# Expert layer with W1's blocks as the stationary operand, W1 staged by ScalarE, and earlier signs for the weights

### What does this kernel compute?

```python
xn = (xt - mu) * jax.lax.rsqrt(var + LN_EPS)
xe = xn[None, :, :] * ln_g[:, None, :] + ln_b[:, None, :]
h = jax.nn.gelu(jnp.einsum('end,edh->enh', xe, W1) + b1[:, None, :], approximate=False)
y = jnp.einsum('enh,ehd->end', h, W2) + b2[:, None, :]
...
out = (weights[:, :, None] * sel).sum(axis=1)
```

### What was edited?

`hidden` now makes the hidden units come out already turned: a 128x128 block of W1 is the stationary operand, and the turned rows (128 columns) move. `turn_hidden`, its PSUM tile and ScalarE's copies are gone, and `output` follows one slot behind instead of two. ScalarE copies the slot's whole W1 (128x2048) into one of two fixed buffers one slot ahead (`stage_w1`). The bias b1 lies along the partitions now, so it is loaded in one small DMA instead of eight that broadcast 512 KB each. SyncE signs expert e-1 after it has issued the loads of expert e. The pads follow the first step of the table.

```diff
-        b1 = sb(nc, ctx, "e_b1", [P, EXPERTS, HID])
+        b1 = sb(nc, ctx, "e_b1", [P, EXPERTS, HC])
...
-        h = [sb(nc, ctx, f"e_h{q}", [P, HID]) for q in range(2)]
+        w1_now = [sb(nc, ctx, f"e_w1_now{q}", [P, H2 * HID]) for q in range(2)]
...
+            sp.dma_start(b1[:], a["ffn_b1"]).then_inc(w_ok, 16)
             for e in range(EXPERTS):
...
-                sp.dma_start(b1[:, e, :], a["ffn_b1"][e].unsqueeze(0).to_broadcast([P, HID])).then_inc(expert_in[e], 16)
...
-            for e in range(EXPERTS):
-                sp.wait_ge(expert_in[e], START + 64)
-                sp.sem_inc(ready, 1)
+                if e:
+                    sp.wait_ge(expert_in[e - 1], START + 48)
+                    sp.sem_inc(ready, 1)
+            sp.wait_ge(expert_in[EXPERTS - 1], START + 48)
+            sp.sem_inc(ready, 1)
...
                     if n == 0:
-                        pe.wait_ge(ready, no + (START + 1))
+                        pe.wait_ge(staged, START + 2 * i + j + 1)
...
-                    for k in range(H2):
-                        last = nc.tensor.matmul(h_ps[:, 2 * q + n, :], xT[q][:, k, :],
-                                                w1[:, e, k * HID + n * 512:k * HID + (n + 1) * 512].rearrange("p e n -> p (e n)"),
-                                                start=(k == 0), stop=(k == H2 - 1))
+                    for c in range(4):
+                        for k in range(H2):
+                            at_w = k * HID + (4 * n + c) * P
+                            last = nc.tensor.matmul(h_ps[:, 2 * q + n, c * P:(c + 1) * P],
+                                                    w1_now[q][:, at_w:at_w + P], xT[q][:, k, :],
+                                                    start=(k == 0), stop=(k == H2 - 1))
                     last.then_inc(h_mm[q], 1)
...
-            steps(pe, ((turn_rows, 1), (hidden(0), 0), (turn_hidden(0), -1), (hidden(1), 0), (turn_hidden(1), -1), (output, -2)))
+            steps(pe, ((turn_rows, 1), (hidden(0), 0), (hidden(1), 0), (output, -1)))
...
-            act.wait_ge(step_ok, START + TABLES)
+            act.wait_ge(step_ok, START + 1)
             for e in range(EXPERTS):
                 first = act.value_load(pad_at[0:1, e:e + 1], min_val=0, max_val=EXPERTS * REGION - P)
                 act.dma_start(t["xd"][bass.ds(first, P), :], pad[:]).then_inc(padded, 16)
             act.wait_ge(padded, START + 16 * (2 + EXPERTS))
+            act.wait_ge(step_ok, START + TABLES)
...
+            def stage_w1(i, j):
+                q, s = j % 2, 2 * i + j
+                no = expert_no(act, i, j)
+                act.wait_ge(ready, no + (START + 1))
+                if begun(i, j - 2):
+                    act.wait_ge(h_mm[q], START + 2 * (i + j // 2))
+                nc.scalar.activation(w1_now[q][:], w1[:, bass.ds(no, 1), :].rearrange("p e n -> p (e n)"), ACT.Copy).then_inc(staged, 1)
...
-            steps(act, ((load, 2), (scale, -3), (copy_turned(0), -1), (gelu(0), 0), (copy_turned(1), -1), (gelu(1), 0)))
+            steps(act, ((load, 2), (stage_w1, 1), (scale, -2), (gelu(0), 0), (gelu(1), 0)))
...
-                    nc.vector.tensor_tensor(h[q][:, n * 512:(n + 1) * 512], h_ps[:, 2 * q + n, :],
-                                            b1[:, e, n * 512:(n + 1) * 512].rearrange("p e n -> p (e n)"),
+                    nc.vector.tensor_tensor(hT[q][:, 4 * n:4 * n + 4, :], h_ps[:, 2 * q + n, :].rearrange("p (c n) -> p c n", n=P),
+                                            b1[:, e, 4 * n:4 * n + 4].rearrange("p e c -> p (e c)").unsqueeze(2).to_broadcast([P, 4, P]),
                                             ALU.add).then_inc(biased[q], 1)
...
-            steps(dve, ((gain, 1), (bias, 0), (output, -2)))
+            steps(dve, ((gain, 1), (bias, 0), (output, -1)))
```

More of the change, by code:

```diff
@@ L2305, in stage_experts @@
         h_ps = ps(nc, ctx, "e_h_ps", [P, 4, 512])
-        hT_ps = ps(nc, ctx, "e_hT_ps", [P, 2, 512])
         y_ps = ps(nc, ctx, "e_y_ps", [P, 512])
-        w_ok, b2_ok, x_mm, x_ok, hT_mm, hT_ok, y_mm, y_ok = sems(nc, ctx, "e", "w_ok b2_ok x_mm x_ok hT_mm hT_ok y_mm y_ok")
+        w_ok, x_mm, x_ok, y_mm, y_ok, staged = sems(nc, ctx, "e", "w_ok x_mm x_ok y_mm y_ok staged")
         consts, step_ok, pad_ok, padded, ready, meta_ok, weight_ok, wy_ok, at_ok, settled, added, token_ok = sems(
@@ L2398, in run @@
                     q, u = j % 2, i + j // 2
-                    no = expert_no(pe, i, j)
-                    e = bass.ds(no, 1)
                     if n == 0:
-                        pe.wait_ge(ready, no + (START + 1))
+                        pe.wait_ge(staged, START + 2 * i + j + 1)
                     pe.wait_ge(x_ok, START + 2 * (2 * i + j) + 2)
@@ L2405, in run @@
                         pe.wait_ge(biased[q], START + 2 * u + n - 1)
-                    for k in range(H2):
-                        last = nc.tensor.matmul(h_ps[:, 2 * q + n, :], xT[q][:, k, :],
-                                                w1[:, e, k * HID + n * 512:k * HID + (n + 1) * 512].rearrange("p e n -> p (e n)"),
-                                                start=(k == 0), stop=(k == H2 - 1))
-                    last.then_inc(h_mm[q], 1)
[L2411 to L2422, removed]
+                    for c in range(4):
[4 more added lines that the diff above has]
+                                                    start=(k == 0), stop=(k == H2 - 1))
+                    last.then_inc(h_mm[q], 1)
                 return run
@@ L2426, in output @@
                 e = expert(pe, i, j)
-                pe.wait_ge(hT_ok, START + 2 * (2 * i + j) + 2)
+                pe.wait_ge(gelu_ok[j % 2], START + 2 * (i + j // 2) + 2)
                 pe.wait_ge(y_ok, START + 2 * i + j)
@@ L2432, in output @@
                 last.then_inc(y_mm, 1)
-            pe.wait_ge(w_ok, START + 32)
+            pe.wait_ge(w_ok, START + 48)
             pe.wait_ge(step_ok, START + TABLES)
-            steps(pe, ((turn_rows, 1), (hidden(0), 0), (turn_hidden(0), -1), (hidden(1), 0), (turn_hidden(1), -1), (output, -2)))
+            steps(pe, ((turn_rows, 1), (hidden(0), 0), (hidden(1), 0), (output, -1)))
         @block.scalar
@@ L2460, in run @@
                     act.wait_ge(biased[q], START + 2 * (i + j // 2) + n + 1)
-                    half = h[q][:, n * 512:(n + 1) * 512]
+                    half = hT[q][:, 4 * n:4 * n + 4, :].rearrange("p c n -> p (c n)")
                     nc.scalar.activation(half, half, ACT.Gelu).then_inc(gelu_ok[q], 1)
[L2463 to L2471, removed]
                 return run
@@ L2536, in bias @@
                     if begun(i, j - 2):
-                        dve.wait_ge(hT_mm, START + 2 * (2 * i + j) + n - 3)
-                    nc.vector.tensor_tensor(h[q][:, n * 512:(n + 1) * 512], h_ps[:, 2 * q + n, :],
-                                            b1[:, e, n * 512:(n + 1) * 512].rearrange("p e n -> p (e n)"),
+                        dve.wait_ge(y_mm, START + 2 * i + j - 1)
+                    nc.vector.tensor_tensor(hT[q][:, 4 * n:4 * n + 4, :], h_ps[:, 2 * q + n, :].rearrange("p (c n) -> p c n", n=P),
+                                            b1[:, e, 4 * n:4 * n + 4].rearrange("p e c -> p (e c)").unsqueeze(2).to_broadcast([P, 4, P]),
                                             ALU.add).then_inc(biased[q], 1)
@@ L2548, in output @@
                 nc.vector.tensor_tensor(y[q][:], y_ps[:, 0:D], b2[:, e, :].rearrange("p e n -> p (e n)"), ALU.add).then_inc(y_ok, 1)
-            dve.wait_ge(w_ok, START + 32)
-            steps(dve, ((gain, 1), (bias, 0), (output, -2)))
+            dve.wait_ge(w_ok, START + 48)
+            steps(dve, ((gain, 1), (bias, 0), (output, -1)))
 SCRATCH = {
@@ L2629 @@
     feed["ffn_ln"] = np.concatenate([f["ln_g"].reshape(EXPERTS, H2, P), f["ln_b"].reshape(EXPERTS, H2, P)], 1).transpose(2, 0, 1)
-    for n in ("W1", "W2", "b1", "b2"):
+    feed["ffn_b1"] = f["b1"].reshape(EXPERTS, HC, P).transpose(2, 0, 1)
+    for n in ("W1", "W2", "b2"):
         feed["ffn_" + n] = f[n]
```

### What does the profiler show before the change?

One profiled execution on the slowest core, in us unless ns is written; L12 is line 12 of the kernel. 1 busy time (PEld: TensorE's weight loads), 2 busy tenths in 40 slices (PEclk: granted clock), 3 DMA queues, 4 the chain that ended last, 5 costly groups with the idle time before them and its releaser, 6 DMA issues. The chain is left out here.

```text
span 4164.7 us, 76617 instructions
## 1 busy us (share of the span) xinstructions
PE 3298.4 (79%) x17378; PEld 2203.3 (53%) x17379; DVE 2871.5 (69%) x5793; ACT 2095.9 (50%) x4438; POOL 1770.1 (43%) x1977
## 2 busy tenths in 40 slices
PE   7884247878878787788872788988886299999998
PEld 5663125555555554455551555555554166666666
DVE  5667749999999899999984667667674133333333
ACT  4555447887777787887761323323222133333333
POOL 0000647776777676666771133333333022222222
PEclk9996569999999999999996899999998699999999
DMA  2223234444445454445476121211211722222221
GB/s 82 72 88 117 65 91 120 122 124 118 123 120 125 120 124 113 121 122 116 120 119 167 27 61 47 71 52 55 67 40 36 240 33 33 33 33 33 33 33 28
DMA packets 383505, 358.70 MB, mean 86 GB/s; under 512 B 169267, under 2 KB 342965, under 8 KB 382948
## 3 DMA queue, kind: packets, MB, share of 16 engines
q1 hardware_dynamic: 297524, 178.07, 17.2%
q0 software_dynamic: 68944, 161.55, 16.3%
q10 hardware_dynamic: 16704, 15.45, 1.4%
HBM read 281.34 MB, written 73.61 MB: 85 GB/s over the span
## 5 line engine op out<-in xcount | busy, mean ns | idle before, releaser
L782 POOL DMA_INDIRECT g_got<-t_table,g_idx x896 | 1005.9, 1123 | 267.4 <-issue 248.4
L926 PE MATMUL g_acc_ps<-g_got,g_sel 128*128 128x260 f32 x1792 | 482.9, 417 | 183.0 <-DVE g_got L1371 139.8
L926 PEld LDWEIGHTS g_acc_ps<-g_got,g_sel 128*128 128x128 f32 x1792 | 361.4, 207 | 296.5 <-issue 230.2
L1314 DVE TENSOR_TENSOR_SCAN m_h<-m_decay,m_state,m_drive 128x448 f32<-128x448 f32 x448 | 504.2, 1167 | 10.5 <-issue 3.5
L2407 PE MATMUL e_h_ps<-e_w,e_xT 128*128 x848 | 400.7, 595 | 31.1 <-SPq L2357 30.7
L2430 PE MATMUL e_y_ps<-e_w,e_hT 128*128 x1696 | 383.8, 379 | 0.8 <-DVE e_y L2548 0.8
L865 PE MATMUL m_y_ps<-m_hc,m_ident 128*128 128x448 f32 x896 | 379.3, 545 | 1.0 <-DVE m_hc L1322 1.0
L2430 PEld LDWEIGHTS e_y_ps<-e_w,e_hT 128*128 128x128 f32 x1696 | 314.1, 190 | 39.6 <-issue 1.4
L2377 POOL COPY e_at<-e_who 128x1 int32 (+1 forms) x106 | 19.2, 181 | 666.4 <-ACT e_wy L2480 661.8
L1061 ACT ACTIVATE m_decay<-m_dt,m_a_neg 128x448 f32<-128x448 f32 x448 | 273.3, 659 | 48.6 <-issue 18.7
L2548 DVE TENSOR_TENSOR e_y<-e_y_ps,e_b 128x256 f32<-128x256 f32 x106 | 45.0, 425 | 324.5 <-PE e_y_ps L2430 324.5
(11 more groups left out here) (447 smaller groups left out, 7086.9 us busy)
## 6 DMA issues: line engine op xcount, KB each, us to landing
g_target<-in_targets SPq DMA_DIRECT2D x448, 128.0 KB
e_w<-in_ffn_W SPq DMA_DIRECT2D x16, 1024.0 KB, 10.0
g_got<-t_table,g_idx POOLq DMA_INDIRECT x896
e_rows<-t_xd ACTq DMA_DIRECT2D x106, 130.0 KB, 2.1
g_idx<-in_edges SPq DMA_DIRECT2D x448, 2.0 KB
t_table<-p_tab SPq DMA_DIRECT2D x14, 462.0 KB, 4.5
p_x<-in_xT SPq DMA_DIRECT2D x14, 448.0 KB, 5.0
t_xnT<-p_xn SPq DMA_DIRECT2D x14, 448.0 KB, 2.6
```

The lines of the kernel that those rows point to most:

```text
L782: nc.gpsimd.indirect_dma_start(out=got[:, q, m, :], out_offset=None, in_=t["table"], in_offset=bass.IndirectOffsetOnAxis(ap=idx[:, q, m, 0 ...
L926: last = nc.tensor.matmul(acc_ps[:, b, 0:D + HEADS], sel[:, s % 2, b * PAIR + m, :], got[:, q, b * PAIR + m, 0:D + HEADS], start=(m == 0), ...
L1314: nc.vector.tensor_tensor_scan(h_t[:, k, :], decay[s % 2][:, k, :], drive[:, k, :], state[:, k, s:s + 1], ALU.mult, ALU.add).then_inc(scan ...
```

### What were the times without the change?

| what | value |
|---|---|
| median of 3 runs | 4156.77 us (4153.17 to 4161.37) |
| profiled execution | 4166.57 us, span 4164.7 us |
| TensorE busy over the span | 3298.4 us (79%) |
| 3240 to 3303 us: granted clock, DMA share | 0.50, 1.00 |
| 3600 to 4000 us: TensorE busy, granted clock | 400.00 of 400.00 us, 1.00 |
| 3600 to 4000 us: VectorE, ScalarE, GpSimd busy | 153.69, 136.98, 97.19 us |
| Gelu on ScalarE, 128x512 from SBUF | 626 ns each |
| copy on ScalarE, 128x512 from PSUM (`e_hT`) | 588 ns each |
| end of the chain in this stage: `e_h_ps`, `e_y_ps`, `e_hT_ps`, `e_x_ps` | 38.0%, 37.2%, 9.5%, 2.4% of 3200 to 4165 us |

### What did the forecast say?

The prediction took TensorE, busy without a gap, to bound the experts. Slots -75, start -35 and DMA sharing +4 summed to -106 us, so 4051 us, between 4025 and 4082.

### Did it help?

| | median | range |
|---|---|---|
| before | 4154.97 us (4 runs) | 4146.23 to 4161.37 |
| after | 4043.28 us (4 runs) | 4039.45 to 4046.97 |

The account below looks back on a forecast made before the run.

Parts of the forecast that it names:

- the turns at 0.87 us: Experts' slot on TensorE: removing eight turns of the hidden blocks takes 0.87 us off a slot of 7.99 us.
- the pitch of the short records: New first product, 32 records: 0.109 us each makes 3.49 us, 0.117 us makes 3.74 us, against 3.44 us before.
- 75 us saved in all: Experts' steady state: 106 slots of 7.17 to 7.42 us save 60 to 87 us, taken as 75.
- the first product keeps its columns: First product on TensorE: 16 x 128 columns replace 4 x 512, with 32 records and weight loads in place of 8.
- The load that was feared not to hide: First product: unhidden 0.19 us loads make it 6.1 us, a slot 9.8 us, the kernel near 4310 us; slower 0.04.
- The copy of W1 was taken at no more than 2.5 us: ScalarE per slot: one copy four times as wide, at most 2.5 us, replaces two copies of 0.59 us.
- the 4.3 forecast: ScalarE's work per slot: about 4.3 us, one slot ahead, so it stays under TensorE.
- 35 us sooner: Start of the experts: the first product, which waited 30.72 us for SyncE's sign, starts near 3268, 35 us sooner.
- The rows were to come 7 us sooner: Start of the experts: the pads come some 7 us sooner; rows were asked for at 3264.53 before.
- one copy of W1 was put behind the rows: Start of the experts: the first product starts near 3268, after the rows and one copy of W1.
- gave back 4 us: Start of the experts: rows and sums share the DMA engines with the weights, 4 us given back.
- the 106 forecast: Whole kernel: -75 for the slots, -35 for the start and +4 given back sum to -106 us.

### Why was the prediction right?

**Main cause.** TensorE set the time of the experts and worked without a gap, and the change took work away from it: eight turns (transposes) of 128x128 per slot. With eight turns put back into the changed kernel, unread by anyone, a slot grew from 7.25 to 8.12 us and the stage by 92.2 us. Against that stands a first product that is 0.13 us dearer per slot (3.57 in place of 3.44), so that the 106 slots together save 78 us: from the start of the first product to the start of the last it was 846.23 us and is 767.88. The second part is the start: the first product starts 29.28 us into the stage in place of 63.65, 34.4 us sooner, mostly because SyncE now gives the sign that an expert's weights are loaded after the next expert's loads, and no longer after those of all eight. Together with 0.3 us at the end that is 113 us within the stage, and the medians differ by 111.7.

**The slot.** The prediction took the turns at 0.87 us and the pitch of the short records between 0.109 and 0.117 us, from a product of 128 columns and one of 129 in earlier stages, and so a slot of 7.17 to 7.42 us and 75 us saved in all. The pitch is 0.112 us (3.57 / 32), the slot 7.25 us and the saving 78 us. The number was right; the step "the first product keeps its columns" missed what sets it. With only 64 of the 128 columns moving, the product still took 3.52 us and the slot 7.25; and in an earlier stage records with weights of 112 columns in place of 128, and 8 columns moving, follow one another every 0.094 us. The pace is now that of the weight loads, 0.110 us for 128 columns of float32 weights. So the regrouping put the product just past the point where the loads hide: in the old form four records of 512 columns took 1.72 us, 0.430 us each, well above one load, and a quarter of that, 0.107 us, is an estimate of what 128 columns would take by themselves.

The Trainium skill, "TensorE: Matmul & The Clock Gate", section "LDWEIGHTS (loading the stationary operand)", gives P / 1.2 ns for a load of P columns, by which an estimate is 107 ns for 128 columns and 93 ns for 112. The 0.110 and 0.094 us measured agree. The Trainium skill, "Perfetto Trace Analysis", section "Identifying the Most-Contended Engine", says that the busy share of the matmuls is not a good measure of how close TensorE is to its limit, and names that of the weight loads among those to use instead. The traces agree as far as they go: TensorE's matmuls were busy for 200 of 200 us before and after, while the weight loads went from 138.18 to 187.50 us. By itself the second figure does not show that the loads became the limit: in the product with W2 the 16 loads of 0.191 us are busy for most of its 3.46 us as well, while its records follow one another at 0.216 us, twice the pace of a load. That takes the run with half of the columns.

**The load that was feared not to hide.** The prediction's way to a slower kernel, 0.19 us for each of the 32 records, did not come: a weight load lasts 0.193 us from its start to its end, but the next one starts 0.11 us after it. The length of a pipelined record is not its cost.

**ScalarE.** The copy of W1 was taken at no more than 2.5 us, four times a Gelu of 512; it took 1.91 us. ScalarE is busy for 98.31 of 200 us, 3.6 us of a slot in place of the 4.3 forecast, and no product in the changed kernel waits for the copy.

**The start.** The prediction said 35 us sooner, with the sign no longer the last to come; the traces show 34.4. That the two agree so closely is partly luck, for two steps missed in opposite directions. The rows were to come 7 us sooner, because the pads were issued sooner; the pads went out 6.3 us sooner into the stage, but the turn of the first rows began only 3.45 us sooner (27.05 us into the stage in place of 30.50). And one copy of W1 was put behind the rows; it was done 3.06 us before them and cost nothing. The sign is most of the gain. In the kernel before, with the early signs alone, the first product started 33.26 us into the stage and the stage became 27.2 us shorter; in the changed kernel, with the signs given after all loads again and nothing else changed back, the product waited 26.09 us for the copy of W1 that hung on the sign, and the stage became 24.1 us longer. With the sign early the rows come last, and so the pads ahead of them (the rows that fill up the ends of the regions) count too: put back behind the whole table of slots, they cost 6.8 us. What the smaller bias load gives by itself was not tried.

**What was off.** The prediction gave back 4 us for rows that share the DMA engines with the weights. In the changed kernel only 0.43 us of such waiting shows on TensorE after the first rows (1.43 us in the execution with half of the columns, where the start is the same); with the early signs alone in the kernel before, where the bias was still broadcast and the pads were late, the third and fourth slots waited 0.56 and 1.51 us. These 4 us and the 3 us too few in the slots are the 7 us by which the stage gained more than the 106 forecast. The medians differ by 111.7 us, 6 more than forecast; the other 2 us between the predicted 4051 and the measured 4043 come from the kernel before, for which the forecast had 4156.77 us (3 runs) and the result has 4154.97 (4 runs).

**What stays open.** Whether the copy of W1 is needed, that is, what the product would take with its weights read from the expert's own place, was not tried.

### What carries over to other kernels?

When one engine works without a gap, count the work that a regrouping takes from it, at start-to-start prices, and expect nearly all of it back. Making the result come out already turned is worth the turns, but it trades few long matmuls for many short ones; at 128 columns of float32 the weight loads just became the pace here, and the product cost the same with 64 columns. A first wait for a whole set of loads deserves attention of its own: sign each part as it lands, and then look at what comes last in its place, here the rows and the pads ahead of them.

### What did the runs show of the hardware that was not expected?

- A float32 product with 128-wide weights that change with each record takes 0.110 to 0.112 us per record, whether 64 or 128 columns move (3.52 and 3.57 us for 32). Half of the arithmetic of the product left out saved nothing: 7.25 us per slot in both. With weights of 112 columns and 8 columns moving it is 0.094 us per record.
- The first product of the stage runs at a lower granted clock (0.53 from 3240 to 3260 us, near the lower of the two levels, 1.2 GHz, after TensorE had waited 48.05 us; 1.00, that is 2.4 GHz, from 3260 us on) and takes 5.51 us for 32 records; the next one takes 3.74 us. Starting sooner does not cost more of it: in the kernel before, where the first product started 34 us later into the stage, its first eight long records took 5.24 us to the next start, against 3.44 us in the loop, so the loss is 1.8 us in both.
